# Values copied from PSUM by ScalarE, their bias folded into division and projection, and attention work in another order

### What does this kernel compute?

```python
qkv = x @ W_qkv + b_qkv
q, k, v = jnp.split(qkv, 3, axis=-1)
...
q = (jax.nn.elu(q) + 1.0) / math.sqrt(E)
k = jax.nn.elu(k) + 1.0
...
kv = jnp.einsum('blhe,blhf->blhef', k_d, v)
mem = jnp.cumsum(kv, axis=1)
k_sum = jnp.cumsum(k_d, axis=1)
q_d = q * decay_q
num = jnp.einsum('blhe,blhef->blhf', q_d, mem)
den = jnp.einsum('blhe,blhe->blh', q_d, k_sum)[..., None] + 1e-06
out = (num / den).reshape(B, L, D)
out = out @ W_out + b_out
mu = jnp.mean(out, axis=-1, keepdims=True)
var = jnp.var(out, axis=-1, keepdims=True)
return (out - mu) / jnp.sqrt(var + LN_EPS) * ln_g + ln_b
```

### What was edited?

The values get no bias on their way to SBUF: ScalarE copies them (`copy_values`) where VectorE added the bias (`add_value_bias`). The division adds -1e-6 c before it multiplies by the reciprocal, and the projection's bias takes in c by three small matmuls ahead of attention. Besides, attend stands ahead of center_h1, pool_scores and project_out in the later iterations, variance_out(2) stands after attend(7) and uses another bank, and divisions and masks stand elsewhere in VectorE's order.

```diff
@@ gpsimd
-            nc.gpsimd.tensor_copy(bias_v2[:].rearrange("p (n c) -> p n c", n=2),
-                                  P("bias_v").unsqueeze(1).to_broadcast([128, 2, D])).then_inc(bias_v_ready, 1)
@@ scalar
+            def copy_values(b):
+
+                act.wait_ge(v_done, b + 1)
+                if b >= 2:
+
+                    act.wait_ge(av_done, b - 1)
+                if b == 0:
+
+                    act.wait_ge(v_zeroed, 3)
+                halves = v_all[b % 2][:].rearrange("p (j r) (a c) -> p j (r a) c", r=2, a=2)[:, :, 0:4:3, :]
+                nc.scalar.activation(halves, bank(VALUE, 2 * D).rearrange("p (j r c) -> p j r c", r=2, c=HEAD),
+                                     ACT.Identity).then_inc(v_ready, 1)
...
-                nc.scalar.activation(sq2[:, g % 2, :], bank(post_y(g)), ACT.Ln, bias=eps_col[:, 0:1])\
+                nc.scalar.activation(sq2[:, g % 2, :], bank(out_var_bank(g)), ACT.Ln, bias=eps_col[:, 0:1])\
...
+            copy_values(0)
             copy_late(0)
             square_of_set(IMG_B)
             q_parts(TEXT_B)
             log_of_set(IMG_B)
             rstd_of_set(IMG_B)
             k_parts(TEXT_B)
+            copy_values(1)
             copy_late(1)
             den_reciprocal(0)
             q_parts(IMG_B)
             k_parts(IMG_B)
+            copy_values(2)
             copy_late(2)
             den_reciprocal(1)
+            copy_values(3)
             copy_late(3)
             square_out(0)
+            copy_values(4)
             rstd_out(0)
             copy_late(4)
             den_reciprocal(2)
             square_h1(0)
+            copy_values(5)
             rstd_h1(0)
             copy_late(5)
             square_out(1)
             exp_pool(0)
+            copy_values(6)
             rstd_out(1)
             copy_late(6)
             den_reciprocal(3)
             square_h1(1)
+            copy_values(7)
             rstd_h1(1)
@@ vector
             def projection_bias():
 
-                dve.wait_ge(v_done, 1)
-                dve.tensor_tensor(out_stat[:, 3:4], P("b_attn_out"), bank(VALUE, 1, at=2 * D), ALU.subtract)\
+                dve.wait_ge(value_bias_done, 2)
+                dve.tensor_tensor(out_stat[:, 2:3], P("b_attn_out"), bank(AV, 1, at=1), ALU.subtract)\
                     .then_inc(w_out_step, 1)
+                dve.wait_ge(w_out_step, 5)
+                dve.tensor_tensor(out_stat[:, 3:4], out_stat[:, 2:3], bank(AV, 1, at=2), ALU.add)\
+                    .then_inc(w_out_step, 1)
+
+            def value_biases():
+
+                dve.wait_ge(value_bias_done, 1)
+                dve.tensor_copy(value_bias[:, 0:1], bank(AV, 1)).then_inc(value_bias_ready, 1)
+                dve.tensor_scalar(value_bias[:, 1:2], bank(AV, 1), -1e-6, None, ALU.mult).then_inc(value_bias_ready, 1)
...
-                dve.tensor_tensor(bcols(att, b), bank(AV, SEQ), bcols(rden, b), ALU.mult).then_inc(att_ready, 1)
+                if b == 0:
+
+                    dve.wait_ge(value_bias_ready, 2)
+                dve.scalar_tensor_tensor(out=bcols(att, b), in0=bank(AV, SEQ), scalar=value_bias[:, 1:2],
+                                         in1=bcols(rden, b), op0=ALU.add, op1=ALU.mult).then_inc(att_ready, 1)
...
             mask(2)
             elu_q(IMG_B)
+            divide(1)
             pair_queries(IMG_B)
             elu_k(IMG_B)
+            mask(3)
             decay_keys(IMG_B)
-            divide(1)
-            add_value_bias(3)
-            mask(3)
+            divide(2)
             running_sums(4)
             running_sums(5)
-            divide(2)
-            add_value_bias(4)
             residual(0)
             mask(4)
             divide(3)
-            add_value_bias(5)
             running_sums(6)
             running_sums(7)
             normalize_h1(0)
             mask(5)
+            divide(4)
             score_shifts(0)
-            divide(4)
-            add_value_bias(6)
             pool_group(0)
             residual(1)
             mask(6)
             divide(5)
-            add_value_bias(7)
             gate_logits(0)
             normalize_h1(1)
             mask(7)
+            divide(6)
             score_shifts(1)
             gate_top(0)
-            divide(6)
             pool_group(1)
@@ tensor
+            mm(bank(AV, 1), P("bias_v"), mean[:, 0:1], start=True, stop=True).then_inc(value_bias_done, 1)
             values(0)
...
+            pe.wait_ge(value_bias_ready, 2)
+            pe.wait_ge(w_out_step, 4)
+            mm(bank(AV, 1, at=1), mean, P("b_attn_out"), start=True, stop=True)
+            mm(bank(AV, 1, at=2), w_out_c[:], value_bias[:, 0:1], start=True, stop=True).then_inc(value_bias_done, 1)
+
             scores(0)
+            pe.wait_ge(w_out_step, 6)
             center_set(IMG_B)
...
             scores(4)
             denominators(2)
+            attend(3)
             center_h1(0)
-            attend(3)
             values(5)
             variance_h1(0)
 
             scores(5)
+            attend(4)
             pool_scores(0)
             project_out(1)
-            attend(4)
             values(6)
             variance_out(1)
 
             scores(6)
             denominators(3)
+            attend(5)
             center_h1(1)
-            attend(5)
             values(7)
             variance_h1(1)
             gates(0)
 
             scores(7)
+            attend(6)
             pool_scores(1)
             project_out(2)
-            attend(6)
-            variance_out(2)
             spread_gates(0)
...
             attend(7)
+            variance_out(last - 1)
             gates(1)
             project_out(last)
```

More of the change, by code:

```diff
@@ L110, in build @@
         mask_all = sb("mask_all", [128, PAIR_COLS])
-        bias_v2 = sb("bias_v2", [128, 2 * D])
+        value_bias = sb("value_bias", [128, 2])
         decay_q = sb("decay_q", [128, SEQ])
@@ L197, in post_x, with out_var_bank @@
             return (POST_X, POST_Y, POST_X, VALUE)[g]
+        def out_var_bank(g):
+            return 0 if g == GROUPS - 2 else post_y(g)
         def post_y(g):
@@ L245, in build @@
         pair_mask_ready = sem("pair_mask_ready")
-        bias_v_ready = sem("bias_v_ready")
+        value_bias_done = sem("value_bias_done")
+        value_bias_ready = sem("value_bias_ready")
         late_masked = sem("late_masked")
@@ L804, in _ @@
             normalize_set(TEXT_B)
[L806 to L818, removed]
             def mask(b):
@@ L936, in keep_gates @@
                     .then_inc(gates_ready, 1)
-            dve.wait_ge(v_zeroed, 3)
+            value_biases()
             projection_bias()
-            add_value_bias(0)
             running_sums(0)
@@ L944, in _ @@
             normalize_set(IMG_B)
-            add_value_bias(1)
             running_sums(2)
@@ L950, in _ @@
             divide(0)
-            add_value_bias(2)
             pair_queries(TEXT_B)
@@ L1178, in values @@
                     pe.wait_ge(v_ready, b)
-                if b == 1:
-                    pe.wait_ge(w_out_step, 5)
                 if b in (2, 3, 5, 7):
@@ L1186, in values @@
                 mm(bank(VALUE, D), xn[:, at:at + LO], qkv[:, 2 * D:3 * D], start=True, stop=True)
-                if b == 0:
-                    mm(bank(VALUE, 1, at=2 * D), mean, P("b_attn_out"), start=True, stop=True)
                 mm(bank(VALUE, D, at=D), xn[:, at + HI:at + SEQ], qkv[:, 2 * D:3 * D], start=True, stop=True)\
@@ L1248, in variance_out @@
                     pe.wait_ge(q_parts_ready[IMG_B], 2)
+                elif g == GROUPS - 2:
+                    pe.wait_ge(masked, BATCH)
                 elif g < GROUPS - 1:
                     pe.wait_ge(pool_exp_ready, PER * g)
-                mm(bank(post_y(g)), mean, sq2[:, g % 2, :], start=True, stop=True).then_inc(out_var_done, 1)
+                mm(bank(out_var_bank(g)), mean, sq2[:, g % 2, :], start=True, stop=True).then_inc(out_var_done, 1)
             def center_h1(g):
```

### What did one profiled run look like?

How to read it: one execution, slowest core, us unless ns; L and a number is a source line. 1 busy time by engine, 2 the same in 40 slices (tenths; PEclk the granted TensorE clock), 3 DMA queues, 4 the chain that set the end, 5 groups by cost and what they waited for, 6 DMA issues and landing times.

```text
span 128.5 us, 2541 instructions
## 1 busy us (share of the span) xinstructions
PE 108.4 (84%) x842; PEld 85.1 (66%) x842; DVE 75.1 (58%) x226; ACT 77.0 (60%) x185; POOL 28.2 (22%) x42
## 2 busy tenths in 40 slices
PE   6996898778999598797986997964996899999990
PEld 6983665525676264454654685944995799999990
DVE  5012466959489966767487688360846655543321
ACT  2102669765996346649364499759562467677651
POOL 2003000002484984095140400005031000000000
PEclk9999999999999999999999999998599999999999
DMA  3998799000000000000000000000000010000000
GB/s 72 409 397 234 308 400 451 21 0 5 5 0 5 0 0 0 5 0 0 0 5 0 0 0 8 0 0 0 0 28 12 16 31 5 28 28 0 28 28 28
DMA packets 3082, 8.21 MB, mean 64 GB/s; under 512 B 256, under 2 KB 2304, under 8 KB 2944
## 3 DMA queue, kind: packets, MB, share of 16 engines
q1 hardware_dynamic: 1872, 6.96, 14.5%
q10 hardware_dynamic: 1200, 1.13, 2.6%
HBM read 7.36 MB, written 0.72 MB: 63 GB/s over the span
## 4 chain that ended last, share of the span: by engine, by line
PE 58%; DVE 20%; ACT 12%; issue 5%; DVEq 2%
PE ps L1073 58%; DVE q_pair L759 2%; DVE q_seq L845 2%; DVE q_exp L841 2%; DVE w_slots L1002 1%; DVEq L1001 1%; DVE k_seq L766 1%; DVE k_sum L850 1%; ACT qk_sum L572 1%; ACT L637 1%; ACT q_seq L455 1%; ACT sq L562 1%; ACT sq L550 1%; ACT q_exp L451 1%; ACT hid_slots L583 1%
## 5 line engine op out<-in xcount | busy, mean ns | idle before, releaser
L1073 PE MATMUL ps<-hid_slots,w_slots 128*128 128x177 f32 x128 | 22.7, 322 | 3.0 <-ACT hid_slots L583 2.5
L583 ACT ACTIVATE hid_slots<-ps,w_slots 128x177 f32<-128x177 f32 x64 | 20.9, 410 | 5.6 <-PE ps L1073 5.3
L1073 PE MATMUL ps<-k_sum,w_slots 128*128 128x177 f32 (+1 forms) x128 | 23.0, 326 | 0.0
L1073 PEld LDWEIGHTS ps<-hid_slots,w_slots 128*128 128x128 f32 x128 | 20.4, 194 | 3.5 <-ACT hid_slots L583 2.7
L1073 PEld LDWEIGHTS ps<-k_sum,w_slots 128*128 128x128 f32 x128 | 20.6, 198 | 0.9 <-DVE w_slots L1002 0.4
L1002 DVE COPY w_slots<-expert_w 128x1029 f32 x16 | 11.2, 698 | 10.5 <-DVE rden L1014 4.2
L647 ACT ACTIVATE eo_slots<-ps,w_slots 128x177 f32<-128x177 f32 x16 | 6.6, 414 | 8.3 <-PE ps L1073 7.0
L423 POOL TENSOR_TENSOR gl<-euler,gl 2x8 f32<-2x8 f32 x3 | 5.0, 1679 | 24.8 <-DVE gl L923 24.8
L1073 PE MATMUL ps<-sq,prm 128*128 128x354 f32 (+2 forms) x24 | 9.4, 475 | 1.0 <-ACT qk_sum L572 0.6
L397 POOL TENSOR_SCALAR_AFFINE_SELECT s_all<-s_all 128x256 f32<-128x256 f32 x16 | 7.7, 503 | 10.5 <-ACT s_all L531 10.5
L531 ACT ACTIVATE s_all<-ps 128x904 f32<-128x904 f32 x8 | 7.4, 922 | 3.3 <-PE ps L1073 3.3
(11 more groups left out here) (129 smaller groups left out, 177.5 us busy)
## 6 DMA issues: line engine op xcount, KB each, us to landing
expert_w<-experts SPq DMA_DIRECT2D x1, 4116.0 KB, 12.6
out<-rden SPq DMA_DIRECT2D x8, 88.5 KB, 1.7
prm<-params SPq DMA_DIRECT2D x1, 645.0 KB, 8.4
patch_in<-patches ACTq DMA_DIRECT2D x1, 588.0 KB, 5.2
patch_in<-patches SPq DMA_DIRECT2D x1, 588.0 KB, 7.0
h<-text ACTq DMA_DIRECT2D x2, 256.0 KB, 9.7
patch_w<-w_patch SPq DMA_DIRECT2D x1, 384.0 KB, 5.0
prm<-params SPq DMA_DIRECT2D x1, 351.5 KB, 5.8
```

Of the source, the lines that this page charges most:

```text
L583: nc.scalar.activation(hid[k % 2][:, c, :], bank(2 * (k % 2) + c // 2, SEQ, at=(c % 2) * SEQ), ACT.Gelu, bias=w_fix[k][:, B1_AT + c:B1_AT ...
L1073: return nc.tensor.matmul(*args, **kw)
```

### What were the times without the change?

| | before |
|---|---|
| median of 3 runs | 130.65 us (130.59 to 132.01) |
| the profiled execution | 130.58 us, span 128.5 us |
| PE busy | 108.4 us (84%) |
| ScalarE (ACT) busy | 77.0 us (60%) |
| VectorE (DVE) busy | 75.1 us (58%) |
| GpSimd (POOL) busy | 28.2 us (22%) |
| chain that ended last | PE 58%, DVE 20%, ACT 12%, issue 5% |

### Faster or slower?

Change in run time: +3.4%.

| | before | with the change |
|---|---|---|
| median | 130.62 us (4 runs, 130.52 to 132.01) | 135.18 us (4 runs, 134.79 to 136.45) |
| ratio | | 1.034, 95% interval 1.024 to 1.044 |
| the profiled execution | 130.58 us, span 128.5 | 134.98 us, span 133.0 |
| mean granted clock of PE | 0.987 | 0.949 |
| busy: PE, DVE, ACT, POOL | 108.4, 75.1, 77.0, 28.2 us | 112.2, 73.7, 79.9, 28.0 us |

The change makes the kernel slower, by 3.4%.

The account below looks back on a forecast made before the run. PE's serial attention iterations, stopping at layer-norm chains, were taken to bound 43 to 66 us, then DVE's chain from residual(2). 65.01 + 7.5 - 2.0 = 70.5 against 70.60 gave 130.3 us, range 129.0 to 131.5.

Parts of the forecast that it names:

- the strongest case on the slower side: ScalarE's copies wait behind exponentials and squares, holding values and denominators back; only 1 us gained ahead of mask(7), then 131.5 us; slower 0.05.
- the lead that it expected of the new order: In the attention pairs, project_out(0) and the reordered attends together were to bring normalize_h1(1) about 2.0 us earlier.
- Project_out(0) 0.6 us earlier: At the first pair's output projection: by the prediction's sum, project_out(0) comes 0.6 us earlier.
- some 0.7 us: Around 33 to 38 us on ScalarE: the second copy of the values may hold the first denominators back by this much.
- About 0.7 us in each of the next two pairs: After project_out(0): attends moved ahead of center_h1 fill PE's wait at the layer norms, gaining about 0.7 us per pair.
- From mask(7) to residual(2), 7.5 us: At the end of attention: with variance_out(2) behind attend(7) and spread_gates(0), this stretch grows from 5.6 to 7.5 us.
- residual(2) gains 0.1 us: At the start of DVE's chain to the expert fetches: residual(2) starts at 70.5 instead of 70.60 us, perhaps half a us gained.
- Small sizes: Bias additions of 0.42 us leave DVE, copies of about that length go on ScalarE; each division grows a few hundredths.

### Why was the prediction wrong?

The forecast was 130.3 us, nearly no change; 135.18 us was measured, outside the range of 129.0 to 131.5 and beyond the 131.5 us named as the strongest case on the slower side. With the clock kept up by filler products it was still 132.33 us, so two steps failed: a wait that the prediction left out, and the lead that it expected of the new order.

**The main cause is PE's clock.** The change puts two small matmuls ahead of the first scores, and they wait for VectorE to read the values' bias, so that TensorE stands still for 1.30 us where it had stood still for 0.6. In that pause the granted clock falls from 1.0 to 0.5 (of the two levels, 2.4 and 1.2 GHz, to the lower) and stays there from 28.8 to 35.7 us; over the whole kernel 13.6 us run at half clock and not 3.3. Before it fell, PE had been busy for 4.4 of 6 us; the kernel before had 4.5 of 6 at the same place, paused 0.6 us and kept its clock. Two runs show it. With four products of ones in the pause and every wait kept, the clock stayed at 1.0 and the time fell from 135.18 to 132.33 us. And in the kernel before, one added wait that stretches the same pause to 1.56 us, with no other edit, dropped the clock for 3.4 us and raised the time from 130.22 to 133.11 us, of which the wait itself is 1 us. The length of the dip does not follow from the pause: with variance_out(2) put back in its old place and everything else as in the change, a pause of 1.29 us was followed by 3.4 us at half clock, and by the first denominators that cost 1.6 us, where the dip of 6.8 us had cost 3.0.

The Trainium skill says in "TensorE: Matmul & The Clock Gate", section "What's actually happening", that the matmul engine's clock has just these two levels and that recent activity decides between them. The trace agrees: the windows show 0.50, 1.00 and mixtures of the two, and filling the pause kept the upper one.

**The first step that failed, by leaving out.** The prediction costed what the change takes from VectorE and puts on ScalarE, and not the matmuls that it adds on PE, nor what they wait for. They are in the diff: a wait for the bias in SBUF ahead of scores(0), and VectorE's order puts the tokens' output (0.42 us) and a normalization (0.69 us) before it. A pause of about 1.2 us could be read from that; that it would cost up to 3 us more by the clock could be feared from the three pauses that already stood there (0.35, 0.40 and 0.61 us between 26 and 29.5 us), but no row of the kernel before proved it.

**Project_out(0) 0.6 us earlier.** With the pause filled and the clock kept it came 0.46 us later, counted from the token projection. The order alone gave 1.55 us; the bias took more back, 1.23 us by the later scores(0) and 0.7 us between it and denominators(0), by ScalarE's late copy. The prediction had the second, "some 0.7 us" behind the k passes, and its size was right: the wait read 0.98 us where it had been 0.28.

**About 0.7 us in each of the next two pairs.** This is the second step that failed. The moved attends gave nothing: center_h1(0) to center_h1(1) took 11.06 us before and 11.16 with the change, with or without the dip. Attend was taken to fill one wait and left another open. Between project_out(1) and variance_out(1) it had covered the chain of score maximum, bias and exp_pool; now PE waits 1.66 us there. Ahead of center_h1(0) PE also met POOL's queue, where 2.0 to 2.6 us of adding beta stand ahead of the sums that the denominators need: with the order alone, 1.55 us of gain became a loss of 0.5 us in that stretch. The prediction looked at PE, DVE and ACT and at POOL not at all. With the clock kept, pool_scores(1), which waits for normalize_h1(1), came 0.9 us later than before and not 2.0 us earlier.

**From mask(7) to residual(2), 7.5 us.** This held: 7.31 us. The conclusion that residual(2) gains 0.1 us fell with the 2.0 us of lead it was set against, of which there was none. With the order alone, this place cost 1.2 us more by the first expert.

**Small sizes.** ScalarE's copy takes 383 ns where the addition took 419, the division 399 ns where it took 332; both as said.

So of 4.6 us, 2.9 are the clock by the medians, and 2.1 by the ratios to the kernel before, which fell from 1.034 to 1.018 when the pause was filled. What is left, 1.018 (1.012 to 1.025), is the order, 1.016 by itself (1.006 to 1.027), and the bias with its pause filled, 1.009 by itself (1.004 to 1.013); the sum, 1.025, is above 1.018 but inside what the intervals leave, so how the rest divides between the two is known only roughly. Not settled is the second dip, at 74 us. It stands in two profiles, of the change and of the change with variance_out(2) put back. It is missing with the pause filled, though the waits nearby are the same; in the kernel before with the new order alone, though PE waits 1.93 us there; and in the kernel before with the one added wait. In the change it cost about 0.3 us up to the first expert; with variance_out(2) put back it lasted 6.8 us and cost 2.8, against the kernel that had the pause filled besides.

### What carries over to other kernels?

Cost the instructions that a change adds ahead of the busiest engine's work, with what each waits for, before the ones that it removes elsewhere: here two matmuls of one column, waiting 0.7 us longer than what stood there, cost 3 us by the clock on top of their wait (1.6 us in another profile). Where PE already pauses several times in a few microseconds, keep a further pause short, or fill it with products nobody needs and see whether the clock holds. Work moved into one wait leaves another: ask what it had covered at its old place, and walk all engines' queues, also that of the least busy one (POOL, 22%), up to the place that is to come earlier.

### What did the runs show of the hardware that had not been expected?

In the changed kernel the clock fell in a pause of 1.30 us, for 6.8 us; PE had been busy for 4.4 us of the 6 from 22 to 28 us. With the same pause in another run (1.29 us) it fell only 1.0 us after PE had gone on, for 3.4 us. In the changed kernel again it stayed at 1.00 through a pause of 1.66 us, from 58.7 us; of the 6 us from 52 to 58 PE had been busy for 5.9.

A VectorE instruction on two columns took 0.87 us where it takes 0.29. The two timelines of the changed kernel, VectorE and POOL:

```profile
58.45 0.87 DVE L883 TENSOR_SCALAR score_bias<-score_neg_max,prm 128x2 f32<-128x2 f32 x1
```

```profile
58.36 0.93 POOL L384 TENSOR_TENSOR qk_sum<-q_seq,k_sum 128x354 f32<-128x354 f32 x1
```

It began just after POOL's multiplication and ended with it (59.32 and 59.29 us); at 83.1 us the same line, with POOL idle, took 0.29 us. The kernel before shows it as well: there the same instruction, begun at 66.61 us behind a mask on POOL, took 0.46 us and ended with it (67.07 and 67.05 us). The Trainium skill has this in "SBUF — State Buffer", section "Who interferes with whom": VectorE and GpSimd have one pair of ports in common, which the first to issue keeps for the whole of its instruction. The trace agrees. Before the change score_bias began 0.18 us ahead of POOL's multiplication and took 0.29 us; the new order put it behind, on the chain that variance_out(1) waits for, and by these durations that is some 0.6 of the 1.66 us.
